# Segment sums ahead of the small products, two sets of rooms for the third time mix, and the last layer moved into the attention's block

### Which function is being tuned?

```python
# the state space layer: chunks of 64 tokens, 64 heads
seg = dAc[:, :, :, None, :] - dAc[:, :, None, :, :]
Lmat = jnp.where(mask[None, None, :, :, None], jnp.exp(seg), 0.0)
y_diag = jnp.einsum('bclhn,bcshn,bclsh,bcshp->bclhp', Ch, Bh, Lmat, xdt)
...
# a time mix
a = a * decay + ekv_t
b = b * decay + ek_t
...
num = nf + nb - ekv + euk * vf
den = df + db - ek + euk
...
# normalisation, as in the last layer
def _layernorm(x, axis=-1, eps=1e-05):
    m = jnp.mean(x, axis=axis, keepdims=True)
    v = jnp.var(x, axis=axis, keepdims=True)
    return (x - m) / jnp.sqrt(v + eps)
...
# the ternary feed-forward layer rounds its weights by one number of the whole matrix
scale = 1.0 / jnp.clip(jnp.mean(jnp.abs(w)), EPS)
return jnp.clip(jnp.round(w * scale), -1, 1) / scale
```

### Which lines change?

Three parts. In the loop, the segment sums of step n + 2 are issued ahead of the small products of step n, and the next block's transposes and states' products ahead of the small products of the tiles 2 and 3; only the decays stay between blocks. The third time mix gets two sets of rooms, one of them in the half of `big` in which the second 2 MB of `w1` land, and its steps are laid out by `tile_at`; the loads are reordered, and the second half of `w1` is issued once the tiles 0 and 2 are stored. The last layer's work is put into the attention's block; there the weights are multiplied with the gated input itself and not with the centred one, and the mean is taken off afterwards through `out_bias[:, o, 0]`, which holds minus the sums of the scaled weights' rows.

```diff
@@ -442,10 +443,19 @@
         second = Cond(nc, k, 1, held_rooms | {
             "e": row(work, (16, 17)) + row(late, (4, 5)), "a": row(wout, range(0, 4)), "c": row(wout, range(4, 8)), "ve": row(y, range(4, 8)),
             "as": (row(four, (0, 1, 0, 1)), row(four, (2, 3, 2, 3)))})
-        one = lambda i: 4 * [work[:, i, :]]
+
         mid2 = sb("mid2", [P, S])
-        third = Cond(nc, k, 2, {"f": one(14), "ek": one(15), "ekv": one(16), "e": one(17), "a": one(18), "c": one(19), "ve": 4 * [mid2[:, :]],
-                                "as": (one(15), one(16))}, mid=4 * [mid2[:, :]], loads=1, spilled=k.kept_mid)
+        W1_REST = k.big.shape[1] - 8 * S
+        in_big = [k.big[:, W1_REST + i * S:W1_REST + (i + 1) * S] for i in range(7)]
+        in_work = row(work, range(14, 20)) + [mid2[:, :]]
+        two = lambda i: 2 * [in_big[i], in_work[i]]
+        third = Cond(nc, k, 2, {"f": two(0), "ek": two(1), "ekv": two(2), "e": two(3), "a": two(4), "c": two(5), "ve": two(6),
+                                "as": (two(1), two(2))}, mid=two(6), loads=1, spilled=k.kept_mid, slots=2)
+
+        def tile_at(n, offset):
+
+
+            return (n - offset) // 8 if 0 <= n - offset < 8 * CT and (n - offset) % 8 == 0 else None
         xs = work[:, 12:16, :]
         k.third = third
 
...
@@ -503,36 +513,37 @@
                 sp.dma_start(moving[COLS + i * NCH:COLS + (i + 1) * NCH, :, :].rearrange("c m (h l) -> c (m h) l", l=CHUNK),
                              scratch[i, :, :].rearrange("h (c l) -> c h l", c=NCH)).then_inc(scr, 16)
 
+            sp.wait_ge(pe_z, HT)
+            apart(sp, k)
+            sp.wait_ge(k.kept, 2 * 16)
+            apart(sp, k)
+            third.sync(sp, 0)
+
+            def keep(j):
+                sp.wait_ge(k.quotient, third.n + j + 1)
+                apart(sp, k)
+                sp.dma_start(k.mid_dram[:, j, :], third.mid[j]).then_inc(k.kept_mid[j % 2], 16)
+
             sp.wait_ge(pool_st, 12)
             apart(sp, k)
             sp.wait_ge(pe_st, 14)
             apart(sp, k)
-            sp.wait_ge(k.kept, 2 * 16)
-            apart(sp, k)
-            third.sync(sp, 0)
-
-            sp.wait_ge(pe_z, HT)
-            apart(sp, k)
-            k.w1.sync(sp, a["w1T"].rearrange("p k n -> p (k n)"))
-
-            def keep(j):
-                sp.wait_ge(k.quotient, third.n + j + 1)
-                apart(sp, k)
-                sp.dma_start(k.mid_dram[:, j, :], mid2[:, :]).then_inc(k.kept_mid, 16)
-
             third.sync(sp, 1)
             sp.wait_ge(k.quotient, 2 * CT)
             apart(sp, k)
             sp.dma_start(wout[:, :, :], a["woutT"]).then_inc(wout_landed, 16)
-            keep(0)
-            third.sync(sp, 2)
+            k.w1.sync(sp, a["w1T"].rearrange("p k n -> p (k n)"))
             sp.wait_ge(dv_conv, 10)
             apart(sp, k)
             sp.dma_start(k.x[:, :, :], a["xT"].rearrange("(j p) t -> p j t", p=P)).then_inc(k.x_landed, 16)
-            k.w1.sync_rest(sp, a["w1T"].rearrange("p k n -> p (k n)"))
+            keep(0)
+            third.sync(sp, 2)
             keep(1)
             third.sync(sp, 3)
             keep(2)
+            sp.wait_ge(k.kept_mid[0], 2 * 16)
+            apart(sp, k)
+            k.w1.sync_rest(sp, a["w1T"].rearrange("p k n -> p (k n)"))
             keep(3)
             sp.wait_ge(pe_yo, HT)
             apart(sp, k)
...
+            def block_decay(m):
+
                 pe.wait_ge(dv_xeo, 2 * m + 2)
                 nc.tensor.matmul(bank[4][:, :], expand[:, :], still[0:PARTS, m, :, :].rearrange("p t e -> p (t e)"), start=True, stop=True).then_inc(pe_ex, 1)
 
@@ -701,6 +714,7 @@
             for n in range(len(SEG_BANK)):
                 seg(n)
             block_states(0)
+            block_decay(0)
@@ -709,6 +723,12 @@
                     pe.wait_ge(dv_y, m)
                 for t in range(TT):
                     n = m * TT + t
+                    if n + len(SEG_BANK) < HT * TT:
+                        seg(n + len(SEG_BANK))
+                    if t == 2 and m + 1 < HT:
+                        block_x(m + 1)
+                    if t == 3 and m + 1 < HT:
+                        block_states(m + 1)
 
                     pe.wait_ge(dv_m, n + 1)
                     apart(pe, k)
@@ -720,10 +740,6 @@
                                     xeo[64 * q:64 * q + 64, m % 2, par, t, 32 * hp:32 * hp + 32],
                                     lmat[64 * q:64 * q + 64, n % ROOMS, 2 * hp + par, :], start=(par == 0), stop=(par == 1))
                     mm.then_inc(pe_yd, 1)
-                    if n + len(SEG_BANK) < HT * TT:
-                        seg(n + len(SEG_BANK))
-                    if t == 1 and m + 1 < HT:
-                        block_x(m + 1)
                     if m == HT - 1 and t < TT - 1:
 
                         if t == 0:
@@ -732,8 +748,7 @@
                             pe.wait_ge(pool_y, TT - 1)
                         out_proj(0, (t,))
                 if m + 1 < HT:
-
-                    block_states(m + 1)
+                    block_decay(m + 1)
 
...
-                    tile = n // 8
-                    if n % 8 == 1:
-                        third.scalar_e(act, tile)
-                    if n % 8 == 4:
-                        third.scalar_scaled(act, tile, 0)
-                    if n % 8 == 5:
-                        third.scalar_scaled(act, tile, 1)
-                    if n % 8 == 7:
-                        third.scalar_inverse(act, tile)
+                    if tile_at(n, 0) is not None:
+                        third.scalar_e(act, tile_at(n, 0))
+                    if tile_at(n, 4) is not None:
+                        third.scalar_scaled(act, tile_at(n, 4), 0)
+                    if tile_at(n, 5) is not None:
+                        third.scalar_scaled(act, tile_at(n, 5), 1)
+                    if tile_at(n, 9) is not None:
+                        third.scalar_inverse(act, tile_at(n, 9))
                     if t == 3 and m in SUM_BLOCKS:
                         some(sums, 1)
+            third.scalar_inverse(act, CT - 1)
             square(HT - 2)
...
+                    if tile_at(n, 1) is not None:
+                        third.vector_fwd(v, tile_at(n, 1), 0)
+                    if tile_at(n, 2) is not None:
+                        third.vector_fwd(v, tile_at(n, 2), 1)
+                    if tile_at(n, 5) is not None:
+                        third.vector_back(v, tile_at(n, 5), 0)
+                    if tile_at(n, 6) is not None:
+                        third.vector_den(v, tile_at(n, 6))
+                        third.vector_back(v, tile_at(n, 6), 1)
+                    if tile_at(n, 11) is not None:
+                        third.vector_finish(v, tile_at(n, 11))
             block_sum(HT - 1)
             yl.close()
 
+            third.vector_finish(v, CT - 1)
             k.w1.vector_total(v)
-            third.vector_finish(v, CT - 1)
             k.w1.vector_scales(v)
             whole(k.w1.vector_out(v))
...
+            for o in range(CT):
+
+                sp.wait_ge(dv_ffn, 3 * o + DONE)
+                apart(sp, k)
+                sp.dma_start(out[o * P:(o + 1) * P, :], k.x_own[:, o, :]).then_inc(k.stored, 16)
+
+            sp.wait_ge(k.stored, CT * 16)
 
         @block.tensor
...
+
+            gated = k.gated_own
+
+            def ffn(o, b):
+
+                for j in (2 * b, 2 * b + 1):
+                    mm = nc.tensor.matmul(bank[SLOTS[o]][:, 0:OWN], k.wf_scaled[:, j, o * P:(o + 1) * P], gated[:, j, :],
+                                          start=(j == 0), stop=(j == CT - 1))
+                if b:
+                    mm.then_inc(pe_ffn, 1)
+
+            pe.wait_ge(k.gate_ready, 3 * CT + 2)
+            pe.wait_ge(dv_norm, N_LN + CT)
+            ffn(0, 0)
+            ffn(1, 0)
+            pe.wait_ge(k.gate_ready, 4 * CT)
+            for j in range(CT):
+                mm = nc.tensor.matmul(bank[3][:, 0:OWN], mean_of[:, :], gated[:, j, :], start=(j == 0), stop=(j == CT - 1))
+            mm.then_inc(pe_stats, 1)
+            ffn(2, 0)
+            ffn(3, 0)
+            ffn(0, 1)
+            pe.wait_ge(dv_norm, N_LN + CT + 1)
+            for j in range(CT):
+                pe.wait_ge(act_stats, j + 1)
+                mm = nc.tensor.matmul(bank[4][:, 0:OWN], mean_of[:, :], centred[:, j, :], start=(j == 0), stop=(j == CT - 1))
+            mm.then_inc(pe_stats, 1)
+            for o in range(1, CT):
+                ffn(o, 1)
...
+            nc.scalar.preload_act_table_set(EXP_LN)
+            for j in range(CT):
+                act.wait_ge(dv_centred, j + 1)
+                nc.scalar.activation(centred[:, j, :], centred[:, j, :], ACT.Square).then_inc(act_stats, 1)
+
+            act.wait_ge(pe_stats, 2)
+            nc.scalar.activation(rstd, bank[4][:, 0:OWN], ACT.Ln, bias=eps[:, 0:1]).then_inc(act_stats, 1)
+            act.wait_ge(act_stats, CT + 1)
```

(125 more changed lines are left out.)

6 lines of the change are left out of this document (3 added, 3 removed).

### What does the profiler show before the change?

How to read it: one execution, slowest core, us unless ns; L and a number is a source line. 1 busy time by engine, 2 the same in 40 slices (tenths; PEclk the granted TensorE clock), 3 DMA queues, 4 the chain that set the end, 5 groups by cost and what they waited for, 6 DMA issues and landing times. The chain is left out here.

```text
span 534.0 us, 7345 instructions; the slowest of 8 cores (520.5 to 534.0 us)
## 1 busy us (share of the span) xinstructions
PE 415.9 (78%) x2630; PEld 234.7 (44%) x2630; DVE 366.3 (69%) x591; ACT 276.7 (52%) x470; POOL 184.0 (34%) x182
## 2 busy tenths in 40 slices
PE   0199995199779677799237687998796799999977
PEld 0033442154446444344033244445682465656656
DVE  4796699956668867766841775296887956688532
ACT  3757964417046648876546984253613344545330
POOL 2663003535534466830000100155645533333200
PEclk9999999569855856889866989799796899999978
DMA  7980002000257362080084000725745000000001
GB/s 221 322 260 6 1 15 29 0 0 2 51 167 237 96 223 82 1 295 41 0 265 207 1 0 2 246 91 139 285 108 158 2 1 0 2 1 2 1 0 39
DMA packets 15415, 48.05 MB, mean 90 GB/s; under 512 B 4564, under 2 KB 6996, under 8 KB 13204
## 3 DMA queue, kind: packets, MB, share of 16 engines
q1 hardware_dynamic: 14516, 41.30, 25.5%
q10 hardware_dynamic: 864, 6.29, 3.4%
HBM read 40.57 MB, written 3.87 MB: 83 GB/s over the span
## 5 line engine op out<-in xcount | busy, mean ns | idle before, releaser
L548 PE MATMUL m_bank<-cin,big 128*128 128x512 f32 (+1 forms) x112 | 52.7, 622 | 17.4 <-DVE cin L215 17.4
L1976 ACT ACTIVATE work<-a_bank,a_nmax 128x128 f32<-128x128 f32 (+3 forms) x64 | 33.2, 523 | 52.6 <-DVE a_nmax L2072 52.5
L2012 POOL TENSOR_SCALAR work<-work,a_total 128x128 f32<-128x128 f32 (+3 forms) x64 | 35.7, 570 | 52.4 <-DVE a_total L2078 52.4
L2072 DVE TENSOR_REDUCE a_nmax<-a_bank 128x1 f32<-128x128 f32 (+3 forms) x64 | 28.3, 484 | 23.8 <-PE a_bank L1857 23.7
L548 PEld LDWEIGHTS m_bank<-cin,big 128*128 128x128 f32 (+1 forms) x112 | 20.9, 193 | 47.3 <-issue 45.3
L1192 DVE TENSOR_TENSOR m_late<-m_late,m_held 128x512 f32<-128x512 f32 x32 | 21.5, 674 | 20.2 <-ACT m_late L891 20.2
L1828 PE MATMUL a_bank<-big,wq 128*128 128x256 f32 x128 | 30.1, 399 | 4.8 <-ACT a_values L1946 4.8
L1901 PE MATMUL a_bank<-a_q,big 128*128 128x256 f32 x128 | 33.2, 386 | 0.0
L1855 PE MATMUL a_bank<-a_keys,a_q 64*128 64x128 f32 (+3 forms) x128 | 29.2, 535 | 4.5 <-ACT work L1976 4.3
L891 ACT ACTIVATE m_late<-m_bank 128x512 f32<-128x512 f32 x32 | 18.7, 592 | 23.0 <-PE m_bank L651 23.0
L718 PE MATMUL m_diag<-m_late,m_xeo 64*32 64x64 f32 x1024 | 20.4, 285 | 12.5 <-DVE m_acc L1182 4.2
(11 more groups left out here) (311 smaller groups left out, 1033.8 us busy)
## 6 DMA issues: line engine op xcount, KB each, us to landing
big<-in_w1T SPq DMA_DIRECT2D x2, 2048.0 KB, 14.3
work<-in_w2T SPq DMA_DIRECT2D x2, 2048.0 KB, 13.6
wq<-in_wq SPq DMA_DIRECT2D x1, 4096.0 KB, 19.9
big<-in_wo ACTq DMA_DIRECT2D x1, 4096.0 KB, 14.4
big<-in_winT SPq DMA_DIRECT2D x1, 2048.0 KB, 21.6
work<-in_fT SPq DMA_DIRECT2D x8, 256.0 KB, 3.1
work<-ek_kept SPq DMA_DIRECT2D x8, 256.0 KB, 4.9
work<-ekv_kept SPq DMA_DIRECT2D x8, 256.0 KB, 6.3
```

The costliest lines, as they stand in the source:

```text
L548: mm = nc.tensor.matmul(out[0:width, :], win[:, i, first:first + width], cin[:, i, :], start=(i == 0), stop=(i == CT - 1))
L1976: nc.scalar.activation(probs[:, n % NP_, 0:w], scores_bank(n)[:, 0:w], ACT.Exp, bias=nmax[:, n % NT:n % NT + 1], accum_out=total[:, n % NT ...
L2012: nc.gpsimd.tensor_scalar(probs[:, n % NP_, 0:w], probs[:, n % NP_, 0:w], total[:, n % NT:n % NT + 1], 1.0, ALU.mult, ALU.mult).then_inc(p ...
L2072: nc.vector.tensor_reduce(nmax[:, n % NT:n % NT + 1], scores_bank(n)[:, 0:w], AX.X, ALU.max, negate=True).then_inc(dv_max, 1)
```

### What were the times without the change?

| | before |
|---|---|
| median of 2 runs | 533.92 us (533.01 to 534.82) |
| the profiled execution | 535.76 us |
| its span, slowest core (core 3) | 534.0 us |
| spans of the eight cores | 520.5 to 534.0 us |
| TensorE matmul busy | 415.9 us (78%) |
| VectorE busy | 366.3 us (69%) |
| ScalarE busy | 276.7 us (52%) |
| GpSimd busy | 184.0 us (34%) |
| load of 2 MB of `w1`, issue to landing | 14.3 us (median of 2) |
| load of 256 KB of `ekv_kept` | 6.4 us (median of the loop's 4) |
| store of 256 KB of `mid_kept` | 5.1 us (median of 4) |

### What was expected?

It took the loop as bound by TensorE's 62.69 us and VectorE's 58.78 us once load waits go, with w1's total on TensorE's path behind it: 534 - 12.5 + 8 - 3 = 526 us. It predicted 526.5 us, between 517 and 535.

### Did it help?

Run time went down by 1.4%.

The changed kernel took 525.80 us (median of 11 runs, 524.86 to 529.28) against 533.84 us for the kernel before (median of 10, 532.21 to 537.55). The ratio is 0.9855, with a 95% interval of 0.9828 to 0.9882: 8 us less, clear of noise, and by less than 2%. The profiled execution took 525.2 us.

What follows compares the result with a forecast made beforehand.

Steps and rivals of the forecast that it cites:

- The loop, 12.5 us off for the loads of the third mix: In the 32-step loop, ScalarE's three load waits, 12.5 us in all, vanish because the second rooms let loads start earlier.
- I add nothing: In the loop, segment sums ahead of small products let exponentials run ahead, but were credited no further gain.
- The floor of the loop: In the loop, TensorE's 62.69 us and VectorE's 58.78 us busy were taken as the floor, giving some 67 us.
- w1's second half late, 8 us back: Behind the loop, w1's total on TensorE's path comes 8 us later against the loop's end, costing 8 us.
- the 7 us that it names: Behind the loop, w1's second half was said to land about 7 us after the loop's end.
- each of the three terms: For w1's landing: tile 2's quotient about 10 us before the loop's end, store 5.1 us, load up to 14.3 us.
- The last layer, 3 us off: In the last layer, products begin some 1.5 us earlier and two gaps close, taking 3 us off.
- its loop term: The 12.5 us taken off the loop, all for ScalarE's waits for the third mix's loads.
- The strongest way to a slower kernel: In the loop TensorE keeps its half clock, gaining nothing, while w1's total comes 8 us later: 539 us; slower had chance 0.07.

### Why was the prediction right in the time, and which steps of it were off?

The time was forecast at 526.5 us (517 to 535), no change beyond 2%, and was 525.8 us. The cause of the gain is the loop: from its first to its last exponential it went from 77.2 to 64.6 us in the median of the eight cores, of which 8.2 us came with the second set of rooms and what was rearranged with it, and 4.4 us with the new issue order on top of that. Of these 12.6 us, 6.3 us were given back right behind the loop, where the second half of w1 now lands late. Which terms missed is said below; that their sum came out is in part luck.

**The loop, 12.5 us off for the loads of the third mix: the size fits the median, the mechanism does not.** The step that failed is "I add nothing" for the segment sums issued in front of the small products. With the second set of rooms and the old order the loop took 69.0 us, with the new order alone 77.7 us, with both 64.6 us. So the rooms, with what was moved for them, are worth 8.2 us, and the order is worth nothing without them and 4.4 us with them. That the median loop fell by just the 12.5 us is chance: these were the waits for loads on core 3, the slowest, while the mean of the cores was 9.8 us, and core 3's own loop fell by 15.6 us (79.5 to 63.9 us). A wait that is taken away is not a gain of its length, as the next resource in the ring (segment sum, exponential, mask, small products) takes part of it back. With the rooms and the old order ScalarE's waits for loads fell from 9.8 to 0.9 us and those for VectorE's steps of the third mix from 7.7 us to nothing, but its waits for segment sums rose from 11.3 to 21.8 us; in all it waited 6.2 us less, and one sum of w1 of 1.9 us had left the loop, which together make up the 8.2 us. The new order takes the waits for segment sums to 16.1 us. The reverse holds for the order alone: ScalarE then has its segment sums early and waits 10.6 us for the loads and 16.9 us for VectorE's third mix. ScalarE works through its program in order, so what stands first and isn't there holds all that follows. The longest such wait of the kernel before, on core 3, shows it: the segment sum is made at 145.96 us, but ScalarE's next instruction waits for a load until 149.10 us, and the exponential of that sum starts at 149.73 us.

```profile
145.96 0.61 PE L651 MATMUL m_bank<-m_moving,m_still 112*128 112x512 bf16 x1
149.10 0.72 ACT L130 ACTIVATE work<-work,u 128x512 f32<-128x512 f32 x1 [6.03 <-DMA work<-ekv_kept]
149.73 0.58 ACT L891 ACTIVATE m_late<-m_bank 128x512 f32<-128x512 f32 x1
```

By the Trainium skill, Perfetto Trace Analysis, section Tensor Engine Instruction, ScalarE, VectorE and GpSimd are strictly first in, first out; the trace agrees in this wait of 6.03 us. Under Best Practices, Trainium Kernel Development and Optimization in the Trainium skill advises double buffering so that transfers overlap with work; here double buffering, with the new last layer but the old order, gave a ratio of 0.9927, and with an order that can use it 0.9855.

**The floor of the loop.** The forecast of some 67 us rested on TensorE's 62.69 us and VectorE's 58.78 us of busy time. TensorE's was no floor: it was busy 51.60 us in the 64 us of the loop on core 6, where the granted clock had risen to 0.79. VectorE comes nearest to one, with 55.19 us busy in those 64 us, and its waits for exponentials fell from 17.5 to 2.2 us in the mean of the cores. That it now sets the loop's length is likely and not shown, since no run gave it less to do.

**Behind the loop, w1's second half late, 8 us back: right in place and kind, too large in the median.** TensorE's total of w1's absolute values came 10.9 us behind the last exponential, not 5.4 us, and the last sum of the projection 6.3 us later (on the slowest cores 8.0 us later). The forecast's terms do not agree with each other: w1's second half may be issued once the third mix's tile 2 is stored, and a store some 10 us ahead of the loop's end, 5.1 us for it and up to 14.3 us for the load put the landing 9.4 us behind the end, and it is from there that the 8 us follow; the 7 us that it names, with two sums of 1.89 us, put the total 10.8 us behind, or 5.4 us later than before. Measured, in the median of the cores, the store was issued 5.0 us ahead of the last exponential and took 2.2 us, the load took 8.9 us, and it landed 6.5 us behind. So each of the three terms was too large, and they partly cancelled. With ScalarE's sums reading the first half alone, all else of the change kept but for the places of two sums, the stretch was 4.3 us shorter (39.6 against 43.9 us) and the kernel took 525.25 us against 529.46 us on the same chip. That this is TensorE's path, as forecast, is seen when its total is moved behind products that need no w1: the stretch took 39.4 us and not 42.4 us although the total was 3 us later. Of the 6.3 us, 5.5 us are the total's own lateness; the rest lies in the stretch from the total to the last sum, which was 30.7 us before, 31.5 us in the changed kernel and 33.2 to 33.5 us in later executions of kernels with w1 early or late, so it is not laid to the change.

**The last layer, 3 us off: mis-sized.** The kernel before with the new last layer and nothing else took 537.65 us against 538.38 us, a ratio of 0.9985 (0.9953 to 1.0017); in the median of the cores the stretch behind the last gated product fell by 0.9 us. The forecast read core 3, the slowest, whose stretch was 17.6 us because its first two groups of eight records ran at half rate, 3.78 us each; from there to 14.0 us it is 3.6 us. On three other cores the same stretch took 13.3 us. The rows of such a core of the kernel before, core 2, show the same idle time of 2.88 us ahead of the layer and no slow records:

```profile
507.20 2.00 PE L2174 MATMUL l_bank<-gated_own,l_mean_of 128*128 128x256 f32 x8 [2.88 <-DVE l_eps L2207]
509.71 2.00 PE L2181 MATMUL l_bank<-gated_own,wq 128*128 128x256 f32 x8 [0.51 <-DVE gated_own L2211]
511.54 1.89 PE L2188 MATMUL l_bank<-l_sq,l_mean_of 128*128 128x256 f32 x8
513.27 5.34 PE L2181 MATMUL l_bank<-gated_own,wq 128*128 128x256 f32 x24
```

The new layer takes 14.0 us on every core. It begins 1.5 us earlier, as forecast, and its products run at the full rate, but it adds four VectorE operations of 0.48 us and one of 0.42 us, and these stand at the end: VectorE takes 5.6 us from the scale to the last sum, of which 4.0 us lie behind TensorE's end, against 1.0 us before. The forecast's sum of durations on TensorE missed that.

**What the forecast did not have:** in the medians 2.9 us more between the feed-forward layer and the last gated product (231.1 to 234.0 us). It is no cost of the change as far as these runs show: the kernel with the old last layer and the new order took 233.6 us in that stretch, the one with the last layer alone 234.0 us, and the changed one 233.2 us when it was run again. It belongs to the one profile of before, or to its chip; which of the two stays open.

**The sum.** In the medians 12.6 for 12.5, 6.3 for 8, 0.9 for 3, and these 2.9 us give -4.3 us (the median end itself moved by 5.7 us, as medians do not add up). The slowest core sets the time, and between the slowest cores of the two profiles, core 3 before and core 6 after, it is 15.2 us for 12.5, 8.0 for 8, 3.6 for 3, and 0.6 us that the forecast did not have; their ends lie 10.6 us apart (531.3 and 520.7 us), while the median of the times fell by 8.0 us. So the forecast gain of 7.5 us (534 to 526.5 us) came near the measured 8.0 us, although its loop term left out the issue order and laid everything to the loads.

The strongest way to a slower kernel, TensorE staying at its half clock through the denser loop, did not happen: over the eight cores the granted clock in the loop was 0.55 to 0.69 before and 0.69 to 0.79 after.

### What carries over to other kernels?

When a second set of buffers takes waits out of an in-order engine, look at what that engine waits for next in the same loop; here the buffers, with what was rearranged for them, gave two thirds of the loop's 12.6 us, the issue order alone nothing, and both together the whole. Before a buffer is lent to another stage, follow what then loads late into it, up to the first instruction that some engine has in front of work that doesn't need it, and move that instruction back. Judge a short last stage over all the cores and not by the slowest one's rows, and count the operations of each engine behind its last input: the end may move to another engine.

### What did the runs show of the hardware?

TensorE's clock rose where its loop got denser. The loop's records take 0.68 us for 32 small products at 1.2 GHz and 0.45 us at 2.4 GHz, and the granted clock of the loop's windows went from 0.61 to 0.79 between core 3 before and core 6 after, so TensorE's busy time fell from 62.94 us (79.5 us of loop) to 51.60 us (64 us). What made it rise was not isolated; with the old order and the new rooms it was 0.71 on core 6 (142 to 206 us). Nor is the clock's own share in the shorter loop. A higher clock alone did not give one in the kernel before, where the core at 0.55 took 75.5 us for the loop and the one at 0.69 took 76.6 us; with the old order and the new rooms the core at 0.50 took 74.1 us and the others, at 0.65 to 0.73, took 66.3 to 69.3 us.

The same idle time of 2.88 us ahead of the last layer was followed by eight records in 3.78 us on one core and in 2.00 us on another, in the same execution. With 1.38 us of idle time ahead of it, the new layer's first eight took 1.99 us, and its stretch was 14.0 or 14.1 us on every core in six profiled executions of kernels that had it.
